# A four-layer graph network: eps added in the variance's aggregation, weights prepared beside the first loads, and other orders on the engines

**Trace summary.** How to read it: one execution, slowest core, us unless ns; L and a number is a source line. 1 busy time by engine, 2 the same in 40 slices (tenths; PEclk the granted TensorE clock), 3 DMA queues, 4 the chain that set the end, 5 groups by cost and what they waited for, 6 DMA issues and landing times.

```text
span 310.1 us, 8197 instructions
## 1 busy us (share of the span) xinstructions
PE 287.2 (93%) x2314; PEld 263.1 (85%) x2314; DVE 270.9 (87%) x1355; ACT 262.0 (84%) x877; POOL 230.8 (74%) x363
## 2 busy tenths in 40 slices
PE   0699999999999999899999999899999999989991
PEld 0589887899979988799988988799997998879991
DVE  1679999979999999987999999987899999987776
ACT  1697898878999799887999789887899879987893
POOL 3877686699985778689986787679988587678910
PEclk9999999999999999999999999999999999999997
DMA  4925330000011850000011471000011100000003
GB/s 108 276 86 181 126 103 2 0 1 3 19 52 52 266 162 0 2 2 2 3 52 54 140 254 51 0 3 0 2 38 51 54 3 0 1 3 0 2 28 115
DMA packets 15983, 17.80 MB, mean 57 GB/s; under 512 B 2752, under 2 KB 11840, under 8 KB 15936
## 3 DMA queue, kind: packets, MB, share of 16 engines
q1 hardware_dynamic: 15936, 17.25, 18.1%
HBM read 13.05 MB, written 4.19 MB: 56 GB/s over the span
## 4 chain that ended last, share of the span: by engine, by line
PE 70%; ACT 22%; DVE 3%; issue 3%; SPq 1%; DMA 1%; ACTq 0%; DVEq 0%
PE bank L917 20%; PE bank L866 9%; PE bank L870 8%; PE bank L845 7%; PE bank L818 5%; PE bank L889 5%; PE bank L903 5%; ACT relu_y L513 4%; ACT expy L512 4%; ACT val L475 4%; ACT hT L444 3%; PE bank L914 3%; PE bank L877 2%; PE bank L872 2%; ACT edgesT L463 2%
## 5 line engine op out<-in xcount | busy, mean ns | idle before, releaser
L352 POOL TENSOR_TENSOR rs<-ve,minus_half 128x2 f32<-128x2 f32 x128 | 90.6, 709 | 54.7 <-DVE ve L584 53.8
L917 PE MATMUL bank<-val,pT 128*128 128x129 f32 x512 | 74.7, 275 | 0.0
L640 DVE SCALAR_TENSOR_TENSOR pT<-bank,val,edgesT 128x256 f32<-128x256 f32 x128 | 55.7, 477 | 14.2 <-PE bank L877 13.5
L917 PEld LDWEIGHTS bank<-val,pT 128*128 128x128 f32 x512 | 68.0, 193 | 0.0
L364 POOL TENSOR_TENSOR h<-h,rs 128x256 f32<-128x256 f32 x96 | 61.4, 640 | 5.0
L570 DVE BATCH_NORM_STATS2 st<-x 128x6 f32<-128x128 f32 x192 | 46.1, 281 | 0.5
L475 ACT ACTIVATE val<-bank,val 128x128 f32<-128x128 f32 x128 | 44.7, 444 | 0.0
L845 PE MATMUL bank<-w_gat,hT 128*128 128x131 f32 x256 | 41.7, 286 | 2.4 <-ACT hT L444 1.2
L358 POOL TENSOR_TENSOR h<-x,mv 128x256 f32<-128x256 f32 x64 | 39.5, 617 | 4.8
L845 PEld LDWEIGHTS bank<-w_gat,hT 128*128 128x128 f32 x256 | 34.3, 194 | 6.6 <-issue 4.2
L818 PE MATMUL bank<-ident,h 128*128 128x128 f32 x192 | 38.3, 282 | 0.2 <-DVE h L589 0.2
(11 more groups left out here) (78 smaller groups left out, 717.1 us busy)
## 6 DMA issues: line engine op xcount, KB each, us to landing
edges<-in_adj SPq DMA_DIRECT2D x32, 256.0 KB, 3.6
xin<-in_x SPq DMA_DIRECT2D x32, 128.0 KB, 2.6
out_x<-result SPq DMA_DIRECT2D x32, 128.0 KB, 1.7
w_rel<-in_L_gnn_weight SPq DMA_DIRECT2D x1, 256.0 KB, 4.6
w_gat<-in_L_gnn_W SPq DMA_DIRECT2D x2, 64.0 KB, 2.0
a_gat<-in_L_gnn_a SPq DMA_DIRECT2D x4, 0.5 KB, 2.1
a_rel<-in_L_gnn_a SPq DMA_DIRECT2D x4, 0.5 KB, 3.2
bias<-in_L_gnn_bias SPq DMA_DIRECT2D x1, 64.0 KB, 4.6
```

The lines of the kernel that those rows point to most:

```text
L352: pool.tensor_tensor(rs[:, k], ve[:, k], minus_half[:, :], ALU.pow).then_inc(rs_ready, 1)
L640: last = dve.scalar_tensor_tensor(pT[:, n % 4, u], bank_z(n)[:, 0], val[:, k, u, D + 2:D + 3], edgesT[:, k, u], ALU.max, ALU.mult)
L917: last = pe.matmul(bank_o(n)[:, t], pT[:, n % 4, u, t * P:(t + 1) * P], values[:, u], start=(u == 0 and layer == 1), stop=(u == T - 1), sk ...
```

**Timings so far.**

| what | value |
|---|---|
| time, median of 3 runs | 312.04 us (311.93 to 312.7) |
| the profiled execution's own time | 311.94 us |
| its span | 310.1 us |
| mean granted TensorE clock | 0.993 of full speed |
| PE busy | 287.2 us (93%) |
| DVE busy | 270.9 us (87%) |
| ACT busy | 262.0 us (84%) |
| POOL busy | 230.8 us (74%) |
| POOL, mean of one pow, subtraction, multiplication | 709, 617, 640 ns |
| chain that ended last | PE 70%, ACT 22%, DVE 3%, issue 3% |
| PE busy in the first 10 us, in 10 to 20 us | 1.68 us, 8.29 us |
| PE busy in the last 10.1 us | 3.71 us |

**Task.**

```python
# 32 graphs of 256 nodes, 128 features; adj holds relation numbers, mostly 0
h = relu(layernorm(x)); x = x + GAT(h, adj, W0, a0)            # layer 0
h = relu(layernorm(x)); x = x + multi_relation(h, adj, a0..a3) # layer 1
h = relu(layernorm(x)); x = x + RGCN(h, adj, weight) + bias    # layer 2
h = relu(layernorm(x)); x = x + elu(GAT(h, adj, W3, a3))       # layer 3

layernorm(x) = (x - mean(x)) / sqrt(var(x) + 1e-5)             # over the 128 features
GAT: Wh = h @ W; e = leaky_relu(Wh @ a[:128] + (Wh @ a[128:]).T, 0.2)
     softmax(where(adj > 0, e, -9e15)) @ Wh
multi_relation: s_r = leaky_relu((h * a_r) @ h.T, 0.2), picked where adj == r+1; softmax @ h
RGCN: sum over r of (adj == r+1) @ h @ weight[r]
```

**Patch.** The statistics of a half row (two triples) get a constant third triple, (0, 0, 128 * 1e-5), written once; the aggregation then gives variance plus eps, and the separate addition on DVE, with its semaphore, goes. The GAT weights and vectors are loaded through ACT's DMA queue, with one transfer for both halves of each vector, and not through SP's between the first loads of x and adj. SP issues x of graph k + 1 ahead of adj of graph k. ACT does one Exp as soon as the constants are there, scales the vectors a into four columns (a_four, 128 x 4), and then copies each product's four columns in one instruction; the two weight matrices have a PSUM bank each. Lags and orders of the stages are new on all engines, and SP's loads and stores have become such a pipeline. WIDE is 8 like SLOTS, so the order of the units stays; two semaphores are split by kind of unit, and the limit on the norms that selects the general code is 5 in place of 8, as the scaled vector enters them.

```diff
-LAG_MAX = 11
+LAG_MAX = 10
+SP_LAG = 8
...
-        st = sb("st", [P, SLOTS, T, 6])
+        st = sb("st", [P, SLOTS, T, 9])
         mv = sb("mv", [P, SLOTS, T, 2])
-        ve = sb("ve", [P, SLOTS, T])
...
-        ps_w = bank[6][:, :]
+        ps_w = [bank[6], bank[7]]
...
+            def load_first(k):
+                sp.dma_start(edges[:, k].rearrange("p t n -> p (t n)"), adj_v[k]).then_inc(edges_loaded[k], 16)
+
             for k in range(SLOTS):
                 sp.dma_start(xin[:, k].rearrange("p t d -> p (t d)"), x_v[k]).then_inc(x_loaded[k], 16)
-                if k == 0:
-                    for i, (w, a) in enumerate(((w0, a0), (w3, a3))):
-                        sp.dma_start(w_gat[i][:, 0:D], w).then_inc(gat_loaded, 16)
-                        sp.dma_start(a_gat[i][:, 0:1], a[0:D, :]).then_inc(gat_loaded, 16)
-                        sp.dma_start(a_gat[i][:, 1:2], a[D:2 * D, :]).then_inc(gat_loaded, 16)
-                sp.dma_start(edges[:, k].rearrange("p t n -> p (t n)"), adj_v[k]).then_inc(edges_loaded[k], 16)
-                if k == 3:
-                    for r, m in enumerate((m0, m1, m2, m3)):
-                        sp.dma_start(a_rel[:, r:r + 1], m.rearrange("(p o) -> p o", o=1)).then_inc(loaded, 16)
+                if 1 <= k <= SLOTS:
+                    load_first(k - 1)
+            load_first(SLOTS - 1)
+            for r, m in enumerate((m0, m1, m2, m3)):
+                sp.dma_start(a_rel[:, r:r + 1], m.rearrange("(p o) -> p o", o=1)).then_inc(loaded, 16)
             sp.dma_start(w_rel[:, :, :], w2.rearrange("r i o -> i r o")).then_inc(loaded, 16)
             sp.dma_start(bias[:, :], b2.rearrange("(o d) -> o d", o=1).to_broadcast([P, D])).then_inc(loaded, 16)
...
-            for rnd in range(ROUNDS):
-                if rnd + 1 < ROUNDS:
-                    for k in range(SLOTS):
-                        load((rnd + 1) * SLOTS + k)
-                for k in range(SLOTS):
-                    store(rnd * SLOTS + k)
+            pipeline([(load_x, SP_LAG, FIRST), (load_edges, SP_LAG, FIRST), (store, SP_LAG + 1, LAST)])
...
+            pool.memset(st[:, :, :, 6:8], 0.0).then_inc(ident_ready, 1)
+            pool.memset(st[:, :, :, 8:9], D * EPS).then_inc(ident_ready, 1)
...
-                pool.wait_ge(ve_ready, nth(ALL, n))
-                pool.tensor_tensor(rs[:, k], ve[:, k], minus_half[:, :], ALU.pow).then_inc(rs_ready, 1)
+                pool.wait_ge(mv_ready, nth(ALL, n))
+                pool.tensor_tensor(rs[:, k], mv[:, k, :, 1], minus_half[:, :], ALU.pow).then_inc(rs_ready, 1)
...
-            pipeline([(subtract_mean, 1, MULTI_REL), (subtract_mean, 1, FIRST),
-                      (inverse_deviation, 0, FIRST), (add_bias, 0, RGCN_REL),
-                      (scale_deviation, 1, MULTI_REL), (inverse_deviation, 0, RGCN_REL),
-                      (subtract_mean, 1, LAST), (scale_deviation, 1, FIRST),
-                      (inverse_deviation, 0, MULTI_REL), (scale_deviation, 1, LAST),
-                      (inverse_deviation, 0, LAST)])
+            pipeline([(scale_deviation, 5, MULTI_REL), (inverse_deviation, 4, FIRST),
+                      (inverse_deviation, 4, LAST), (scale_deviation, 5, LAST),
+                      (scale_deviation, 5, FIRST), (subtract_mean, 4, LAST),
+                      (inverse_deviation, 4, MULTI_REL), (add_bias, 4, RGCN_REL),
+                      (inverse_deviation, 4, RGCN_REL), (subtract_mean, 4, MULTI_REL),
+                      (subtract_mean, 4, FIRST)])
...
-            act.wait_ge(ident_ready, 7)
-            act.wait_ge(wT_done, 2)
+            for i, (w, a) in enumerate(((w0, a0), (w3, a3))):
+                act.dma_start(w_gat[i][:, 0:D], w).then_inc(gat_loaded[i], 16)
+                act.dma_start(a_gat[i][:, :], a.rearrange("(c p) o -> p (c o)", c=2), allow_slow_non_contiguous=True).then_inc(gat_loaded[i], 16)
+            act.wait_ge(ident_ready, 9)
+            act.activation(junk[:, 0:1], ones[:, :], ACT.Exp)
             for i in range(2):
-                last = act.activation(w_gatT[i][:, :], ps_w[:, i * D:(i + 1) * D], ACT.Copy)
-            last.then_inc(wT_ready, 1)
-
-            act.wait_ge(wa_done, 2)
-            act.activation(norms[:, :], ps_w[:, 256:260], ACT.Square).then_inc(norms_ready, 1)
+                act.wait_ge(gat_loaded[i], GAT_WEIGHTS)
+                act.activation(a_four[i][:, 0:1], a_gat[i][:, 1:2], ACT.Copy)
+                act.activation(a_four[i][:, 1:2], a_gat[i][:, 0:1], ACT.Copy, scale=1 - SLOPE)
+                act.activation(a_four[i][:, 2:3], a_gat[i][:, 1:2], ACT.Copy, scale=SLOPE - 1)
+                act.activation(a_four[i][:, 3:4], a_gat[i][:, 1:2], ACT.Copy, scale=SLOPE).then_inc(a_scaled, 1)
+                act.wait_ge(wT_done, i + 1)
+                act.activation(w_gatT[i][:, :], ps_w[i][:, 0:D], ACT.Copy).then_inc(wT_ready, 1)
             for i in range(2):
-                act.activation(w_gat[i][:, D:D + 1], ps_w[:, 257 + 2 * i:258 + 2 * i], ACT.Copy)
-                act.activation(w_gat[i][:, D + 1:D + 2], ps_w[:, 256 + 2 * i:257 + 2 * i], ACT.Copy, scale=1 - SLOPE)
-                act.activation(w_gat[i][:, D + 2:D + 3], ps_w[:, 257 + 2 * i:258 + 2 * i], ACT.Copy, scale=SLOPE - 1)
-                last = act.activation(w_gat[i][:, D + 3:D + 4], ps_w[:, 257 + 2 * i:258 + 2 * i], ACT.Copy, scale=SLOPE)
-            last.then_inc(constants, 1)
+                act.wait_ge(wa_done, i + 1)
+                act.activation(w_gat[i][:, D:D + 4], ps_w[i][:, 256:260], ACT.Copy).then_inc(constants, 1)
+            for i in range(2):
+                last = act.activation(norms[:, 2 * i:2 * i + 2], ps_w[i][:, 256:258], ACT.Square)
+            last.then_inc(norms_ready, 1)
...
-            pipeline([(scale_v, 5, LAST), (mask_edges, 2, FIRST), (upper_part, 5, MULTI_REL),
-                      (exponentials_of_s, 4, FIRST), (take_hT, 3, MULTI_REL), (take_pT, 6, MULTI_REL),
-                      (scale_hT, 3, MULTI_REL), (exponentials, 5, MULTI_REL), (take_mh, 6, RGCN_REL),
-                      (scale_v, 5, FIRST), (take_hT, 3, FIRST), (take_edgesT, 3, FIRST),
-                      (normalize, 4, RGCN_REL), (exponentials_of_s, 4, LAST), (take_hT, 3, LAST),
-                      (elu_parts, 7, LAST)])
+            pipeline([(scale_hT, 3, MULTI_REL), (mask_edges, 2, FIRST), (scale_v, 4, LAST),
+                      (take_hT, 2, LAST), (scale_v, 4, FIRST), (exponentials_of_s, 3, FIRST),
+                      (take_hT, 2, MULTI_REL), (take_pT, 5, MULTI_REL), (exponentials, 4, MULTI_REL),
+                      (take_hT, 2, FIRST), (take_edgesT, 3, FIRST), (upper_part, 3, MULTI_REL),
+                      (elu_parts, 6, LAST), (normalize, 2, RGCN_REL), (take_mh, 4, RGCN_REL),
+                      (exponentials_of_s, 3, LAST)])
...
-            def add_eps(n, layer, g):
-                k = g % SLOTS
-                dve.wait_ge(mv_ready, nth(ALL, n))
-                dve.tensor_scalar(ve[:, k], mv[:, k, :, 1], EPS, None, ALU.add).then_inc(ve_ready, 1)
...
-            pipeline([(add_eps, 1, FIRST), (residual, 8, RGCN_REL), (statistics, 0, FIRST),
-                      (add_eps, 1, LAST), (elu, 10, LAST), (add_x, 11, LAST), (minus_mean, 2, RGCN_REL),
-                      (invert_sums, 7, LAST), (residual, 8, FIRST), (add_eps, 1, RGCN_REL),
-                      (statistics, 0, LAST), (residual, 8, MULTI_REL), (add_eps, 1, MULTI_REL),
-                      (take_z, 5, MULTI_REL), (rectify, 2, MULTI_REL), (mean_and_variance, 0, FIRST),
-                      (statistics, 0, MULTI_REL), (take_rows, 5, FIRST), (statistics, 0, RGCN_REL),
-                      (invert_sums, 7, FIRST), (take_rows, 5, LAST), (invert_sums, 7, MULTI_REL),
-                      (mean_and_variance, 0, MULTI_REL), (mean_and_variance, 0, LAST),
-                      (mean_and_variance, 0, RGCN_REL)])
-
-            dve.wait_ge(z_taken, COUNTS[ATTEND][-1])
+            pipeline([(invert_sums, 8, LAST), (statistics, 1, LAST), (mean_and_variance, 1, LAST),
+                      (minus_mean, 3, RGCN_REL), (take_z, 6, MULTI_REL), (statistics, 1, RGCN_REL),
+                      (rectify, 3, MULTI_REL), (residual, 8, RGCN_REL), (invert_sums, 8, FIRST),
+                      (statistics, 1, MULTI_REL), (mean_and_variance, 1, RGCN_REL), (add_x, 10, LAST),
+                      (residual, 8, FIRST), (statistics, 1, FIRST), (invert_sums, 8, MULTI_REL),
+                      (take_rows, 6, LAST), (residual, 8, MULTI_REL), (take_rows, 6, FIRST),
+                      (mean_and_variance, 1, FIRST), (elu, 9, LAST), (mean_and_variance, 1, MULTI_REL)])
...
-            pe.wait_ge(gat_loaded, GAT_WEIGHTS)
+            pe.wait_ge(ident_ready, 9)
             for i in range(2):
-                pe.transpose(ps_w[:, i * D:(i + 1) * D], w_gat[i][:, 0:D], ident[:, :]).then_inc(wT_done, 1)
-            pe.wait_ge(wT_ready, 1)
+                pe.wait_ge(gat_loaded[i], GAT_WEIGHTS)
```

(127 more changed lines are left out.)

18 lines of the change are left out of this document (8 added, 10 removed).

**Outcome.** Faster: a run takes 2.9% less time than it did.

The kernel with the change takes 303.57 us (median of 6 runs, 303.24 to 305.09); the kernel before, timed beside it, 312.18 us. The ratio is 0.971, with a 95% interval of 0.9684 to 0.9736. The forecast was 307.0 us.

A forecast was written before the change was run, and what follows sets the result against it. PE was taken to bound the kernel between start and end, with POOL bounding the first graph. From 312.04 us, 4.5 for the start and 0.5 for orders and lags gave 307.0 us, range 303.5 to 311.3.

The forecast's parts named there:

- Eps was given nothing: Between start and end: PE busy 39.11 of 40 us (40 to 80 us), so removing DVE's 128 additions gains nothing.
- The new orders: New orders and shorter lags of the last stages: not sizeable from the profile rows, taken as 0.5 us gained.
- The start: Before layer 0's first product: weights leave the shared load queue, product 4.5 to 5 us earlier; 4.5 us counted.
- the weights' own chain: At the start: flight on the other queue, transposes and copies must finish in time for a first product at 7.2 to 7.7 us.
- the forecast's 6.1: First graph, bounded by POOL: after pow, subtraction and multiplication, h is there at about 6.1 us.
- that flight: At the start: the weights' load on the other queue, counted as 2 us.
- the first product's lead: First product of layer 0: 4.5 to 5 us earlier; POOL's pace of about 2.0 us a graph keeps part from PE.
- The strongest way to the other side: Layer 1: PE waits for ACT, 0.25 us in each of 32 units, adds 8 us, giving 315.5 us; slower overall 0.12.

**Why the forecast had the side right and its terms wrong.**

The main cause of the gain is that 128 small additions of eps left DVE while the engines' orders were rearranged: with the additions put back into the changed kernel, and nothing else, it took 310.34 us in place of 303.57. That is 6.8 of the 8.6 us. With the additions on DVE but their result read by nobody, it took 313.52 us. So DVE's time for them costs that much even where no engine waits for their result; what POOL's wait for them adds or takes away is not separated.

**Eps was given nothing, since PE bounds the steady part and DVE has slack there.** This step failed. PE was busy for 39.11 of 40 us from 40 to 80 us, the stretch that was read, and DVE for 35.19, and both are averages over layers with different limits. The next stretch of the kernel before has DVE at 38.62 of 40 us, beside PE's 39.09:

```profile
80.00:120.00 40.00, 39.09 (x335) 35.32 (x334) 38.62 (x185) 36.75 (x126) 31.22 (x48) 1.00 0.35 107
```

At the passage from layer 2 to layer 3, where PE has units of both (a unit is one layer of one graph), it needs 1.3 us a graph for layer 2, while POOL's pow, multiplication and subtraction for layer 3 take about 1.8, fed by DVE. With the additions put back, the seven units of that passage took 14.2 us in place of 13.1, four times in the kernel. PE waited there for POOL's h, 0.25 us each time, and POOL had reached its first subtraction for layer 3 0.7 us later. With the additions that nobody reads they took 14.3, and PE waited for DVE's result pT, up to 0.5 us each time. An addition of two numbers a partition also isn't its 169 ns (median) throughout: one that began during a multiplication of POOL took 520 ns and ended with it, and the longest took 552.

**The new orders were put at 0.5 us.** Alone, with the additions in, they gave a ratio of 0.9944, 1.7 us (the spans of the two profiled executions differ by 0.1 us only). In a round they win 0.6 us at the passage from layer 1 to 2, where PE had waited up to 0.8 us for ACT's copy of pT, and 1.1 at that from layer 3 to the next layer 0, where ACT was busy for 3.09 of 3.09 us a graph; and they lose 0.5 at the passage from 0 to 1 and 1.0 at that from 2 to 3. (A round is the four layers of 8 graphs; there are four.) The last loss is the one that goes when the additions go. So the two parts of the change are worth more together than apart: eps alone, in the old orders, made the kernel slower, 315.76 us and a ratio of 1.0079. The sum added terms that don't add. The two together without the new start were not timed.

Why eps alone costs time: POOL starts its subtraction earlier, and it then overlaps an instruction of DVE that reads two tensors in SBUF. That instruction's median went from 418 to 828 ns. The passages in which this happens, from layer 3 to the next layer 0, got 0.7 us longer each, 2.0 us in all; the profiled execution lost another 2.1 in its first group, where PE took up its faster pace only at 21.5 us and not at 15.8. The Trainium skill, "SBUF — State Buffer", section "Who interferes with whom", says that a DVE instruction with two SBUF inputs contends with a GpSimd instruction that reads SBUF, and calls the shared port pair an exclusive lock. The trace agrees: DVE's instruction began 0.25 us after the subtraction and took 0.83 us in place of 0.42, and the subtraction, begun during the instruction of DVE before that one, took 0.79 in place of 0.62. By that section `tensor_scalar`, the form of the addition, can contend as well where its operands allow a two-port mode; here one took 0.52 us, begun during a multiplication of POOL.

**The start was put at 4.5 us, with the first product at 7.2 to 7.7 us.** It came at 9.95 us, 2.25 earlier than before, and the new start alone gave a ratio of 0.9956, 1.4 us; in the changed kernel the first group's layer 0 ended 1.4 us earlier. The condition that the forecast named, that the weights' own chain is through by then, didn't hold. POOL had h ready at 6.9 us, near the forecast's 6.1. But the last vector of the weights took 4.4 us from its issue at 2.19 (the last one before took 2.05 us, with half the bytes and fewer loads under way), and the second matrix's transpose and product stand in PE's program ahead of the first graph, though only layer 3 uses them. The mis-sized term is that flight: 2 us were counted. The forecast also took the first product's lead over nearly whole. PE did its first products at about half its later pace, four instructions in 1.24 us and not 0.61, until 16.1 us here and 15.8 before, so a lead of 2.25 us at the first product was 1.4 at the group's end. Behind the first two graphs, DVE still waited 1.59 us for the third x.

**The strongest way to the other side** was that the new orders make PE wait for ACT. They can: with the edges' work one step earlier on ACT and two on PE the kernel took 334.79 us, with 27.3 us of such waits. In the change as made, PE's waits for pT vanished.

Not settled: which of the moved stages wins the two passages, whether other places for the addition would have cost less than those tried, and what sets the moment at which PE takes up its faster pace.

**What to carry to other kernels.**

Read a pipeline of layers by its passages, not by a stretch of 40 us: in a passage two layers' work meets, another engine is full, and a small instruction there takes longer than elsewhere (an addition 0.43 to 0.52 us here, against a median of 0.17). An instruction taken off DVE lets POOL start earlier, and it may run into DVE's next instruction; retune the order together with the removal, and time the removal alone before believing its price. A preparation that isn't needed until later should not stand in an engine's program before the first work.

**What the runs showed of the hardware.**

An instruction of DVE on 128x256 numbers with two SBUF inputs took 418 ns at the median and 828 when POOL's 128x256 subtraction ran beside it in more than half of the cases; a DVE addition on 128x2 numbers ranged from 154 to 552 ns. A load of 1 KB of scattered 4-byte pieces took 4.4 us while x and adj were being loaded, against 2.05 us for 0.5 KB in a quieter start. Four instructions of PE on 128x131 numbers took 1.24 us at the start and 0.61 later, and the change came at 14.3 to 17.5 us in six of the eight profiled executions, at 21.5 and 26.7 in the others. Taking 128 instructions off an engine that is 87% busy changed the time by +2.5 us in one order of the stages and by -6.8 us in another.
